# A gated feed-forward kernel: weight codes expanded in place, most block casts on ScalarE, input blocks loaded in two parts

## The edit

- Codes are loaded straight into the buffer in which they are expanded (the codes buffer of 4 KB is gone), both tiles of a pair by one function, at the end of the step before; from the fourth pair on one activation of 2048 columns does a ramp for both tiles, with half as many ramps.
- ScalarE makes the casts of all combinations in steps 8 to 39, but for those of x in steps 26, 30, 34 and 38; before, it made those of x in steps 27, 31, 35 and 39 alone.
- The sums of a block are made in another order: the second is written over the first (`ta`) and `tb` holds an independent one.
- There are six staging slots in place of four, and ten in steps 40 to 46.
- A block of x is loaded in two parts, each as soon as the half that it overwrites has been used.
- In the opening the ramps and the casts of the second weight pair move ahead of the early blocks of x, which move back; VectorE's list follows.

```diff
-X_ORDER = [0, 1, 2, 4, 5, 3, 6]
+X_ORDER = [0, 4, 1, 2, 5, 6, 3]
+ACT_JOB_AT = {s: jobs_at(s)[0] for s in range(8, 40) if jobs_at(s) and (PASS[s][1] or s not in XJOB_AT)}
+ACT_JOBS = list(ACT_JOB_AT.values())
-        RAMP_AT[_s] = (_u + 2, 0, 10) if _j == 0 else (_u + 2, 10, 16)
+        RAMP_AT[_s] = (_u + 2, 0, 4) if _j == 0 else (_u + 2, 4, 8)
-NSLOT = 4
+NSLOT = 6
+NALL = 10
+MORE_AT = range(40, 47)
+ACT_ITEMS = ["t4", "l0", "l4", "t6", "t5", "l1", "l2", "l5", "t3", "l6", "l3"]
+ACT_CUT = [0, 1, 2, 4, 7, 9, 11]
...
+    if w >= NARROW:
+        return [(2, i) for i in range(NR)]
...
-                for r in (0, 1):
-                    sp.dma_start(blk[:, r, :, :], xnsc[...]).then_inc(blk_in, 16)
+                    sp.wait_ge(t_made, 4 * JOB[old] + (4 if r else 2))
+                    sp.wait_ge(c_lo, lo_count(old, 2 if r else 0))
+                sp.dma_start(blk[:, r, :, :], xnsc[...]).then_inc(blk_in[r], 16)
...
-                act.dma_start(codes, src.rearrange("p k m -> p (k m)")).then_inc(codes_in, 16)
+                for tile in range(w_tiles(w)):
...
+                    act.dma_start(yb[2 * (w % 2) + tile].bitcast(I32), src.rearrange("p k m -> p (k m)")).then_inc(codes_in[w % 2][tile], 16)
...
+                buf = ypair[w % 2] if tile == 2 else yb[2 * (w % 2) + tile]
...
+                job = ACT_JOB_AT.get(s)
                 if s < TOTAL:
                     p1_copy(s)
+                if job:
+                    c_high(job, 0)
+                    c_high(job, 4)
...
-                    v_.tensor_tensor(tb, b22, ta, ALU.subtract).then_inc(t_made, 1)
+                    v_.tensor_tensor(ta, b22, ta, ALU.subtract).then_inc(t_made, 1)
...
+            w_item(1, 0)
             first_half(0)
+            for i in (1, 2, 3, 4, 5, 6, 7, 9):
+                w_item(1, i)
+            for tt in (14, 15):
+                dve.wait_ge(xs_out[nat_slot(tt)], 16)
+            second_half(0)
+            for i in (8, 10, 11, 12):
+                w_item(1, i)
             early_made(4)
-            second_half(0)
-            for i in range(13):
-                w_item(1, i)
             early_made(5)
```

More of the change, by code:

```diff
@@ L75 @@
 SPARE = [s for s in range(4, 40) if PASS[s][0] % 2]
-STAT_AT = {3: {0: 16, 3: 17}, 4: {0: 18, 1: 19, 2: 20, 3: 21, 4: 22}, 6: {k: 23 + k for k in range(6)}, 7: {1: 29, 2: 30, 3: 31}}
+STAT_AT = {3: {0: 16, 3: 17}, 4: {0: 18, 1: 19, 2: 20, 3: 21, 5: 22}, 5: {5: 23}, 6: {0: 24, 1: 25, 3: 26, 5: 27},
+           7: {0: 28, 1: 29, 3: 30, 5: 31}}
 ROOTS_AT = 8
@@ L163, with slot_uses @@
             STAGED["d", _d, _o] = len(STAGED)
-NSLOT = 4
+NSLOT = 6
+NALL = 10
+MORE_AT = range(40, 47)
+STAGE_AT, SLOT, SLOT_USE = [], [], []
+for _s in range(TOTAL + 2):
+    for _n in range(sum(7 for _c in jobs_at(_s)) + (len(DOWN_OPS[DOWN_AT[_s][1]]) if _s in DOWN_AT else 0)):
+        STAGE_AT.append(_s)
+for _n, _s in enumerate(STAGE_AT):
+    _k = NALL if _s in MORE_AT else NSLOT
+    SLOT.append((SLOT[-1] + 1) % _k if SLOT and SLOT[-1] + 1 <= _k else 0)
+    SLOT_USE.append(SLOT[:-1].count(SLOT[-1]))
+def slot_uses(k, last):
+    return SLOT[:last + 1].count(k)
 JOB_CUT = [0, 3, 6, 9, 12, 15, 18]
-JOB_ITEMS = ["h0", "h1", "l0", "t4", "h2", "l1", "t5", "h4", "l2", "h5", "l4", "t3", "l5", "t6", "h3", "l3", "h6", "l6"]
+JOB_ITEMS = ["h0", "t4", "l0", "h4", "t6", "l4", "h1", "t5", "l1", "h2", "h5", "l2", "l5", "t3", "h6", "l6", "h3", "l3"]
+ACT_ITEMS = ["t4", "l0", "l4", "t6", "t5", "l1", "l2", "l5", "t3", "l6", "l3"]
+ACT_CUT = [0, 1, 2, 4, 7, 9, 11]
 SOON_CUT = [0, 8, 13, 18, 18, 18, 18]
-W_CUT = {5: [0, 0, 0, 1, 2, 3, 5], 8: [0, 0, 0, 1, 2, 3, 8], 13: [0, 0, 2, 3, 5, 5, 13], 4: [0, 0, 0, 0, 0, 0, 4],
+W_CUT = {5: [0, 0, 0, 1, 2, 3, 5], 8: [0, 0, 0, 1, 2, 3, 8], 13: [0, 0, 3, 5, 6, 6, 13], 4: [0, 0, 0, 0, 0, 0, 4],
          9: [0, 0, 0, 0, 0, 0, 9], 1: [0, 0, 0, 1, 1, 1, 1], 0: [0] * 7}
@@ L201, in ramp_order @@
         return [(0, i) for i in range(NR)]
+    if w >= NARROW:
+        return [(2, i) for i in range(NR)]
     return [(0, 0), (0, 1), (0, 2), (0, 3), (1, 0), (0, 4), (1, 1), (0, 5), (1, 2), (0, 6), (1, 3), (0, 7),
             (1, 4), (1, 5), (1, 6), (1, 7)]
+RAMP_BASE = [sum(len(ramp_order(v)) for v in range(w)) for w in range(NU + NDOWN + 1)]
 def ramp_count(w, tile, i):
-    return w_base(w, 2 * NR, NR) + ramp_order(w).index((tile, i)) + 1
+    return RAMP_BASE[w] + ramp_order(w).index((tile, i)) + 1
 def build(nc, x, xt, gu_codes, d_codes, scales, out):
@@ L252, in build @@
         scl = [carve(160, 4), carve(164, 4)]
-        codes = carve(168, 4, I32)
+        ypair = [carve(144 + 8 * i, 8) for i in range(2)]
         sa, sb_ = carve(172, 2), carve(174, 2)
@@ L347, in build @@
         c_lo = sem("c_lo")
-        st_out = [sem(f"st_out{i}") for i in range(NSLOT)]
-        codes_in = sem("codes_in")
+        st_out = [sem(f"st_out{i}") for i in range(NALL)]
+        codes_in = [[sem(f"codes_in{b}{i}") for i in (0, 1)] for b in (0, 1)]
         ramps = sem("ramps")
@@ L599, in _ @@
                 if s + 1 in XJOB_AT and s not in XJOB_AT:
-                    load_blocks(("x",) + XJOB_AT[s + 1])
+                    for r in (0, 1):
+                        load_blocks(("x",) + XJOB_AT[s + 1], r)
                 if s in GRAM_AT:
@@ L603, in _ @@
                     if not g:
-                        sp.wait_ge(c_lo, JOB["x", 3, 3] * 7 + 7)
+                        for k in range(NSLOT, NALL):
+                            sp.wait_ge(st_out[k], 16 * SLOT.count(k))
                     else:
@@ L700, in _, with load_codes @@
             a_ = nc.scalar
[L702 to L708, removed]
-                act.dma_start(codes, src.rearrange("p k m -> p (k m)")).then_inc(codes_in, 16)
-            def ramp(w, n):
[L712 to L717, removed]
+            def load_codes(w):
+                if w >= 2:
+                    if w - 2 >= NU:
+                        act.wait_ge(d_lo, 7 * (w - 2 - NU) + 7)
+                    else:
+                        act.wait_ge(w_lo, w_base(w - 1, 7, 1))
+                for tile in range(w_tiles(w)):
+                    t = TILE_BASE[w] + tile
+                    src = gu_codes[t] if t <= 2 * LAST else d_codes[t - 2 * LAST - 1]
+                    act.dma_start(yb[2 * (w % 2) + tile].bitcast(I32), src.rearrange("p k m -> p (k m)")).then_inc(codes_in[w % 2][tile], 16)
+            def ramp(w, n):
+                tile, i = ramp_order(w)[n]
+                buf = ypair[w % 2] if tile == 2 else yb[2 * (w % 2) + tile]
                 scale, bias, alpha = RAMPS[i]
                 if i == 0:
[L720 to L727, removed]
+                    for k in range(w_tiles(w)):
+                        if tile in (2, k):
+                            act.wait_ge(codes_in[w % 2][k], 16 * sum(1 for v in range(w % 2, w + 1, 2) if w_tiles(v) > k))
+                    src = buf.bitcast(I32)
                 else:
@@ L779, in load_xb @@
                 last = STAGED["x", 2 + j, 3, o]
-                for k in range(NSLOT):
-                    act.wait_ge(st_out[k], 16 * ((last - k) // NSLOT + 1))
+                for k in range(NALL):
+                    if slot_uses(k, last):
+                        act.wait_ge(st_out[k], 16 * slot_uses(k, last))
                 act.dma_start(xreg[:, j, o, :, :, :], xsc[j, o, :, :, :, :]).then_inc(xb_in[j][o], 16)
@@ L960, in _ @@
                 ramp(0, n)
-            for n in range(3):
+            for n in range(6):
                 ramp(1, n)
@@ L964, in _, with early_highs @@
                 normal(tt)
-            def early_highs(e):
-                for g in range(NG):
-                    early_high(e, g)
+            ramp(1, 6)
+            def early_highs(e, w, a, b):
+                early_high(e, 0)
+                early_high(e, 1)
+                for n in range(a, b):
+                    ramp(w, n)
+                early_high(e, 2)
             early_evac(0, (0,))
@@ L987, in _ @@
             early_high(2, 1)
-            for o in (1, 3, 6, 2):
+            for o in (6, 1, 3, 2):
                 w_high(0, o)
+            for n in range(9, 12):
+                ramp(1, n)
             early_high(2, 2)
@@ L1008, in ramps_of @@
                     ramp(w, n)
-            ramps_of(0, 0, 1)
+            load_codes(2)
+            ramp(1, 12)
             p1_copy(0)
-            ramps_of(0, 1, 3)
+            w_high(1, 0)
+            for n in range(13, 16):
+                ramp(1, n)
             sil_a(0)
-            ramps_of(0, 3, 4)
-            ramps_of(1, 0, 1)
-            for o in W_ORDER:
+            for o in (4, 5, 6, 1, 3, 2):
                 w_high(1, o)
+            early_highs(4, 2, 0, 2)
             store_w(0)
-            early_highs(5)
+            load_codes(3)
+            early_highs(5, 2, 2, 4)
             p1_copy(1)
-            ramps_of(1, 1, 2)
-            early_highs(6)
+            early_highs(6, 2, 4, 7)
             sil_a(1)
-            early_highs(7)
```

(48 more changed lines are left out.)

134 lines of the change are left out of this document (64 added, 70 removed).

## What the kernel has to compute

```python
xn = _layernorm(x)                                  # x: 4 x 1024 x 1024, f32
# attention over the batch index, for each of the 1024 positions l:
q = transpose(xn, (2, 0, 1))
scores = einsum('lnc,lmc->lnm', q, q) / c ** 0.5
s = xn + transpose(einsum('lnm,lmc->lnc', softmax(scores), q), (1, 2, 0))
# feed-forward with 4-bit weights, codes int32, one scale for 64 inputs
Wg, Wu, Wd = (NF4[codes] * scales for gate, up, down)   # I = 2752, H = 1024
g = silu(einsum('bsi,hi->bsh', silu(einsum('bsh,ih->bsi', xn, Wg))
                             * einsum('bsh,ih->bsi', xn, Wu), Wd))
out = x + s * g
```

## The kernel as it stood

| | before |
|---|---|
| median of three runs | 2548.71 us |
| the profiled execution's own time | 2553.62 us |
| its span | 2551.5 us |
| PE busy | 2427.7 us, 95% |
| DVE busy | 1647.6 us, 65% |
| ACT busy | 992.2 us, 39% |
| idle time of PE ahead of the matmuls of L1700, all of the span | 67.8 us |
| of it, released by the subtraction for weights, L1229 | 23.8 us, 2 waits, longest 15.7 us, both between 100 and 240 us |
| idle time of PE between 590 and 1010 us, released by the sum of L1490 | 16.3 us, 7 waits |
| the same, by the silu of L932 | 9.2 us, 3 waits |
| the ramps, L731 | 520 of them, 574.4 us, 1142 ns each |

### One profiled run, no edit

The page is one execution under the profiler, slowest core; times in us unless marked ns, Lnnn a source line. Parts: engine busy times, 40 slices in busy tenths (PEclk is TensorE's granted clock), DMA queues, the critical chain, the costliest instruction groups (busy, mean ns, idle before and its releaser), DMA issues.

```text
span 2551.5 us, 30326 instructions
## 1 busy us (share of the span) xinstructions
PE 2427.7 (95%) x11214; PEld 1112.5 (44%) x11214; DVE 1647.6 (65%) x2866; ACT 992.2 (39%) x1261; POOL 84.1 (3%) x72
## 2 busy tenths in 40 slices
PE   2789999999999989999999999999999999999999
PEld 2334444444444434444444444444444444444444
DVE  8878887778988866787888886654532431431431
ACT  7776766766666434444455522111000001000001
POOL 0000000000000000000000000000011001011011
PEclk6889999999999999999999999999999999999999
DMA  7666665756656587655556654227876777777764
GB/s 249 214 192 219 212 200 197 225 168 235 232 193 221 183 318 242 225 180 198 194 197 203 215 182 154 106 79 284 349 281 274 302 290 287 276 280 291 313 261 161
DMA packets 171855, 579.52 MB, mean 227 GB/s; under 512 B 17632, under 2 KB 42896, under 8 KB 153916
## 3 DMA queue, kind: packets, MB, share of 16 engines
q1 hardware_dynamic: 136716, 289.21, 33.5%
q10 hardware_dynamic: 34992, 288.37, 30.0%
HBM read 388.76 MB, written 188.75 MB: 226 GB/s over the span
## 4 chain that ended last, share of the span: by engine, by line
PE 75%; DVE 10%; DMA 7%; issue 4%; ACT 2%; SPq 1%; POOL 0%; DVEq 0%; POOLq 0%; ACTq 0%
PE ps L1700 44%; PE ps L1846 30%; DMA arena<-xnsc 2%; DMA isc<-arena 2%; DVE arena L1325 2%; DMA arena<-in_x 2%; DVE arena L1204 1%; DVE arena L1318 1%; DVE arena L1229 1%; ACT arena L731 1%; PE ps L1657 1%; DVE arena L1495 0%; DVE arena L1490 0%; DMA xsc<-arena 0%; DVE arena L1253 0%
## 5 line engine op out<-in xcount | busy, mean ns | idle before, releaser
L1700 PE MATMUL ps<-arena 128*128 128x512 f16 x7152 | 1574.2, 383 | 67.8 <-DVE arena L1229 23.8
L1700 PEld LDWEIGHTS ps<-arena 128*128 128x128 f16 x7152 | 703.6, 99 | 925.7 <-issue 57.8
L1846 PE MATMUL ps<-arena 128*128 128x512 f16 x3696 | 797.9, 379 | 0.0
L731 ACT ACTIVATE arena<-arena,bias_t 128x1024 f32<-128x1024 f32 (+1 forms) x520 | 574.4, 1142 | 39.5 <-DMA arena<-in_gu 24.5
L1846 PEld LDWEIGHTS ps<-arena 128*128 128x128 f16 x3696 | 361.7, 98 | 436.1
L1325 DVE TENSOR_TENSOR arena<-arena 128x512 f16<-128x512 f32 x364 | 248.6, 684 | 22.5 <-ACT arena L884 20.7
L932 ACT ACTIVATE arena<-ps,gate_back 128x512 f32<-128x512 f32 x84 | 57.5, 684 | 370.2 <-PE ps L1700 370.1
L1116 ACT ACTIVATE arena<-arena,e_d 128x512 f32<-128x512 f32 x48 | 34.6, 721 | 424.3 <-DVE arena L1622 219.4
L1318 DVE CAST arena<-arena 128x512 f16<-128x512 f32 x336 | 137.0, 420 | 53.5 <-DMA isc<-arena 47.3
L696 POOL TENSOR_TENSOR arena<-arena 128x512 f32<-128x512 f32 x64 | 82.1, 1292 | 2454.3 <-DMA arena<-in_xt 2151.7
L942 ACT ACTIVATE arena<-arena,gate_back 128x512 f32<-128x512 f32 x84 | 60.5, 721 | 239.5 <-DVE arena L1492 231.0
(11 more groups left out here) (110 smaller groups left out, 1095.1 us busy)
## 6 DMA issues: line engine op xcount, KB each, us to landing
isc<-arena SPq DMA_DIRECT2D x308, 256.0 KB, 2.3
arena<-wdsc ACTq DMA_DIRECT2D x28, 2816.0 KB, 10.2
arena<-isc ACTq DMA_DIRECT2D x28, 2816.0 KB, 18.0
arena<-xnsc SPq DMA_DIRECT2D x48, 1024.0 KB, 10.8
wsc<-arena ACTq DMA_DIRECT2D x21, 1792.0 KB, 6.4
arena<-in_x SPq DMA_DIRECT2D x48, 512.0 KB, 6.0
arena<-in_gu ACTq DMA_DIRECT2D x43, 512.0 KB, 4.5
wdsc<-arena SPq DMA_DIRECT2D x77, 256.0 KB, 2.1
```

The lines of the kernel that those rows point to most:

```text
L731: a_.activation(buf, src, ACT.Prelu, bias=bias_t[:, i:i + 1], scale=scale, alpha=alpha).then_inc(ramps, 1)
L1700: ins = t_.matmul(ps[:, bank, :], wreg[:, b, w, wa, k, :], xreg[:, j, o, k, xa, :], start=start and (k, wa, xa) == (0, 0, 0), stop=stop an ...
L1846: ins = t_.matmul(ps[:, bank, :], ring_w[b][:, k, wa, g, :], ring_i[b][:, k, xa, :], start=first and (k, wa, xa) == (0, 0, 0), stop=r not ...
```

## A guess before measuring

TensorE was taken to bound nearly the whole span; 25 us won between 600 and 1000 us plus 7 us in the opening made 32 us, so 2549 - 32 = 2517 us, between 2492 and 2552 us.

## On the chip

Change in run time: -1.4%.

The changed kernel took 2513.82 us (median of four runs, 2510.75 to 2515.22) beside 2547.34 us before (the three runs above and a fourth): a ratio of 0.9863, 95% interval 0.9842 to 0.9884. That is 33.5 us, and it lies close to the 2517 us of the forecast. The profiled execution of the changed kernel took 2514.81 us, its span is 2513.0 us.

What follows compares the result with a forecast made beforehand.

Steps and rivals of the forecast that it cites:

- The opening: Between 130 and 240 us: second weight pair made earlier, early blocks of x moved back; 7 of 21 us won.
- the forecast's first reason: In 600 to 1000 us: 112 casts leave VectorE for ScalarE, 47 us, a third of it inside this stretch.
- TensorE bounds the span, and only its idle stretches can be won: Whole span: gains only where TensorE idles or clocks lower; about 21 us (130-240 us) and 46 us (600-1000 us) lost.
- one of three causes: 600 to 1000 us: VectorE late from 172 of 200 us busy, 28 us slot waits, 21 us waits for x casts.
- More slots take away VectorE's waits for stores: 600 to 1000 us: six and ten slots replace four, against VectorE's 28 us of slot waits; no separate gain given.
- A block in two early parts: 600 to 1000 us: earlier loads of x, against VectorE's 21 us waiting for ScalarE's casts; no separate gain given.
- Wider ramps count as nothing: ScalarE's ramps made wider: counted as no gain.
- the forecast's case for a slower kernel: 20 steps with casts: ScalarE's list delays p1's copy or silu 2 us each, 40 us lost, near 2557 us; slower 0.18.
- the 25 us forecast in the middle: 600 to 1000 us: 25 of the 46 us lost there won by moved casts, added slots and early block parts together.

## Looking back

### Why the time came out as forecast, and the reason only in part

The change made the kernel 33.5 us faster, from 2547.3 to 2513.8 us, mainly because VectorE no longer halts in the middle of its list: not for staging slots, and little for ScalarE's casts of x. Between 590 and 1010 us it had waited 28.1 us for stores to leave the slots and 20.7 us for those casts; after, the first is gone and the second is 5.9 us. TensorE, which had stood there behind VectorE's late sums (16.3 us) and ScalarE's silus (9.2 us), does 140 more matmuls between 600 and 1000 us, 30 us of work: 20 us come from idle time, the rest from the granted clock, 0.97 on the mean before and 0.99 after. Two parts of the change did this, the new order of a block's sums and the added slots: on a kernel without the moved casts and the early block loads the order is worth 22.7 us with four slots, and the added slots are worth another 8.9 us. The opening is the second cause: with that of before put back alone 13.3 us are lost. The moved casts, the forecast's first reason, won nothing. The parts' prices overlap and don't add up to 33.5 us.

Point by point:

- **TensorE bounds the span, and only its idle stretches can be won: right.** The forecast counted 46 us lost between 600 and 1000 us and 21 us between 130 and 240 us, and said that about half could be had. 30 us came from the first. The last 800 us, which it left out, hold as many matmuls as before (3676 before, 3674 after).
- **Moving 112 casts to ScalarE frees VectorE of 47 us, a third of it in the stretch that counts: this step failed.** The casts moved at the price forecast and won nothing. With only the casts put back the kernel took 2509.4 us instead of 2513.8 us; put in alone, on a kernel with the new order of the sums but four slots and late block loads, they made 2528.1 us of 2523.9 us. With the order of before they were not tried. With the casts put back VectorE is busy for 97 of 100 us while TensorE never stops: what had made it late was where it halted, not how much it had to do. The forecast read its 86% as one of three causes. The Trainium skill, Perfetto Trace Analysis, section "Identifying the Most-Contended Engine", says to take the engine with the highest occupancy first, and for VectorE to go by occupancy. In this stretch that does point at VectorE (172 us of 200, beside 81 us of weight loads, by which the section has TensorE judged), but the occupancy was no measure of what could be won: it rose, to 181 us of 200 in the changed kernel and above 95% with the casts put back, while TensorE's idle time went.
- **More slots take away VectorE's waits for stores: right, though the forecast gave them no price of their own.** With four slots put back alone the kernel took 2530.3 us; the slots are worth 16.5 us beside the moved casts and early blocks, 8.9 us without these, 15.1 us without the new order as well. Whether six or ten of them matter wasn't tried apart.
- **The order of the sums: left out of the forecast, and the largest single term.** With the order of before the kernel took 2546.7 us where it took 2523.9 us (four slots), and 2531.6 us where it took 2515.1 us (six and ten slots): 22.7 and 16.5 us. VectorE's waits for ScalarE's casts of x are what differs, 26.3 against 5.8 us and 24.0 against 5.8 us. In the new order VectorE has a sum to make from the block before its first subtraction that needs ScalarE's cast, and the next casts are ready by then; in the old one it began with a subtraction that stood behind the block's load and a cast. Part of it reached TensorE by ScalarE: its waits for a silu there are 14.2 us with the order of before and 5.7 us with the new one (13.4 and 6.5 us with more slots), since late casts stand ahead of the ramps and the silu on ScalarE's list. How much each of these made is not shown: the runs changed order, in-place sum and the place of ScalarE's casts together, and the order was not put back alone on the changed kernel.
- **A block in two early parts: right in kind, if small.** Before the change ScalarE's casts of x waited 22.2 us for the block's load, as the forecast said. With the block loaded late again the kernel took 2518.1 us, 4.3 us more, with intervals that overlap a little. With the new order of the sums VectorE's wait behind these casts was already 5.8 us, in place of 26.3 us, with the load as late as before.
- **The opening: right in kind, but sized at half of what it is.** The forecast gave it 7 us; with the opening of before the kernel took 2527.1 us, 13.3 us more. The second weight pair had held TensorE up for 15.7 us and no longer does; three new waits behind ScalarE's copy and silus (6.8, 4.2 and 5.2 us) took part of that back, but not all.
- **Wider ramps count as nothing: probably a few us too low.** One tile a ramp took 2518.9 us, 5.1 us more, with overlapping intervals. The Trainium skill, Perfetto Trace Analysis, section "Optimizing Scalar/DVE Operations", gives ScalarE a fixed part of about 93 ns for each operation in SBUF (of the engine's busy time; in a profiled duration about twice that) and says that grouping pays where the engine is full. The trace agrees in direction: two ramps of 1024 columns take 1.142 us each, one of 2048 columns takes 1.996 us. In a row they gain less: three narrow ones end after 3.21 us, three wide ones after 6.06 us, so they start 1.03 and 2.03 us apart, and a pair in one saves some 0.04 us. From 600 to 800 us ScalarE wasn't full either (156 of 200 us).
- **ScalarE's list may block, and hold p1's copy or a silu back for TensorE (the forecast's case for a slower kernel, 2 us in each of 20 steps): it does, but at few places.** Between 240 and 600 us the changed kernel does 28 matmuls fewer than before, and 14 of them come back when the casts do. The largest block was new and had nothing to do with casts: the second pair of down codes was loaded too late, behind reloads, and held a silu for TensorE by 7.2 us. Loading it three steps earlier, with the opening's two silus moved, gave 2504.2 us; with the casts back as well, 2502.2 us, faster than the kernel before and the changed one.

That the time met the forecast so closely is luck in part, errors that cancel: the 25 us forecast in the middle were for casts, slots and early blocks, of which the casts won nothing, and 30 us were measured with an order of sums that the forecast left out; the opening brought about 6 us more than forecast, and 6 us that the forecast didn't count were lost between 240 and 600 us.

What stays open: why nothing is won without the order of the sums. With the order, slots, casts and block loads of before, but the new opening, codes in place and wide ramps, the kernel took 2546.7 us, no less than before. It had 779 matmuls done by 240 us against 725, and lost most of them again: 1716 against 1724 from 240 to 600 us, and 1609 against 1641 from 600 to 1000 us. Part of it is known: between 590 and 1010 us TensorE's waits for VectorE's sum fell from 16.3 to 8.9 us, but those for ScalarE's silus rose from 9.2 to 14.2 us, and 6.8 us came in for the silu behind the late down codes, which costs the changed kernel 7.2 us too. Whether the codes in place, the wide ramps ahead of the silus or the new order of the weights' casts, which stayed in, did the rest was not tried.

### What to carry to other kernels

Where a bound engine waits for a helper, look at what the helper itself waits for before taking work off it: here the gain came with 49 us of VectorE's halts, not with less work for it, and they went by reordering its list and ScalarE's (an independent sum ahead of the first operation that needs another engine) and by more staging buffers. A part that moves work between helpers should be run alone: this one carried its casts for nothing. When buffers are reused in place, see how early the next load can be issued; one issued three steps later than it could be stood in front of a silu that TensorE needed.

### What the runs showed of the hardware

- The 22 loads of down codes, 512 KB each, landed 5.2 us after their issue in the median. The pair issued at 912 us, behind reloads of weights and x, in a stretch where the DMA engines were busy for 98% (905 to 935 us), took 13.4 us, and ScalarE stood for 13.3 us. With the second pair issued three steps earlier none of the 22 took more than 8.4 us.
- An idle gap cost more than itself: in that stretch TensorE stood for 7.2 us, and then worked at a granted clock of 0.50 (its lower level, 1.2 GHz) from 931 to 935 us, 10 matmuls in 4 us; at 1.00 it did 24 in the next 5 us. With the codes loaded earlier that wait was 1.6 us, the clock stayed at 1.00 (its upper level, 2.4 GHz) from 905 to 935 us, and between 900 and 1000 us 441 matmuls were done instead of 401, 8.6 us.
- The busy time of a helper was no measure of the room it has: 97.18 us of 100 on VectorE with the casts put back, at the same 100% on TensorE.
